# Where strip 0's windows and W1l's transposes stand in the opening of a GNN kernel

## The diff under test

In `first_plan`, T 2 and 3 move from behind strip 1's U pieces to behind strip 2's X pieces (places 8 and 9 of the 24 in `rest`, where they had 6 and 7). The windows are spread over the first four fifths of the places: five for every four places, so that the last of the 25 stands behind place 19, where it stood behind place 23. The small matmuls keep their place numbers. VectorE makes batch 9 ahead of the load of the flag; batches 10, 11 and 12 follow one place earlier each in `finish_first`, and `take_slots(1)` stands ahead of the fourth `low_part` instead of the fifth.

```diff
             for s in range(1, HOIST):
-                rest += [("X", (s, 0)), ("X", (s, 1))] + [("U", (s, m)) for m in range(HT)]
-                if s == 1:
+                rest += [("X", (s, 0)), ("X", (s, 1))]
+                if s == 2:
                     rest += [("T", 2), ("T", 3)]
+                rest += [("U", (s, m)) for m in range(HT)]
             rest += [("T", k) for k in range(4, WBANKS)]
             after = {8: [("M", 0)], 10: [("P", 0)], 11: [("S", 0)], 12: [("D", 0)], 13: [("O", 0), ("S", 1)],
                      15: [("L", 0), ("S", 2)], 17: [("J", 0), ("S", 3)], 19: [("S", 4)], len(rest) - 1: [("R", 1)]}
             for i, piece in enumerate(rest):
                 plan.append(piece)
                 plan += after.get(i, [])
-                until = 2 + (WPS - 2) * i // (len(rest) - 1)
+                until = min(WPS, 2 + (WPS - 2) * 5 * i // (4 * (len(rest) - 1)))
                 plan += [("W", k) for k in range(made, until)]
                 made = until
@@
             dve.wait_ge(odd_summed, 1)
             V.tensor_copy(flag, bank[DEG][0:1, AT_ODD:AT_ODD + 1]).then_inc(flag_ready, 1)
 
+            hot_batch(0, 9)
+
             def finish_first():
                 join_rows(1)
                 for c in range(NSPLIT):
-                    if 9 + c < batches_in(0):
-                        hot_batch(0, 9 + c)
-                    if c == 4:
+                    if c < 3:
+                        hot_batch(0, 10 + c)
+                    elif c == 3:
                         take_slots(1)
                     dve.wait_ge(high_ready, c + 1)
                     low_part(x_in[0:T, c * XC:(c + 1) * XC, :], c * XC, XC, 0)
```

## What the kernel has to compute

```python
def sage_conv(x, edge_index, Wl, bl, Wr):
    src, dst = (edge_index[0], edge_index[1])
    msg = x[src]
    agg = jax.ops.segment_sum(msg, dst, num_segments=N_NODES)
    cnt = jax.ops.segment_sum(jnp.ones((edge_index.shape[1],), x.dtype), dst, num_segments=N_NODES)
    agg = agg / jnp.maximum(cnt, 1.0)[:, None]
    return agg @ Wl.T + bl + x @ Wr.T
h = jax.nn.relu(sage_conv(x, edge_index, W1l, b1l, W1r))
out = sage_conv(h, edge_index, W2l, b2l, W2r)
result = _layernorm(x + out, axis=-1)      # x: 3125 x 256, hidden 512, 53125 edges sorted by dst
```

## Baseline

| what | before |
|---|---|
| time, median of 3 runs | 531.45 us (530.66 to 534.27) |
| the profiled execution: time, span | 531.27 us, 529.4 us |
| TensorE (PE) busy over the span | 503.7 us (95%) |
| VectorE (DVE), ScalarE (ACT), GpSimd (POOL) busy | 256.6, 166.7, 47.1 us |
| PE busy, 28 to 34 us | 5.64 of 6.00 us, granted clock 1.00 |
| PE busy, 34 to 42 us | 5.89 of 8.00 us, granted clock 0.79 |
| PE busy, 42 to 50 us | 8.00 of 8.00 us, granted clock 1.00 |
| PE busy, 50 to 60 us | 6.69 of 10.00 us, granted clock 1.00 |
| PE busy, 60 to 72.5 us | 10.02 of 12.50 us, granted clock 1.00 |
| PE busy, 72.5 to 529.4 us | 449.33 of 456.90 us, granted clock 1.00 |
| PE's share of the chain that ended last | 86% |

### Its profile

How to read it: one execution, slowest core, us unless ns; L and a number is a source line. 1 busy time by engine, 2 the same in 40 slices (tenths; PEclk the granted TensorE clock), 3 DMA queues, 4 the chain that set the end, 5 groups by cost and what they waited for, 6 DMA issues and landing times.

```text
span 529.4 us, 6738 instructions
## 1 busy us (share of the span) xinstructions
PE 503.7 (95%) x2619; PEld 286.0 (54%) x2619; DVE 256.6 (48%) x567; ACT 166.7 (31%) x312; POOL 47.1 (9%) x40
## 2 busy tenths in 40 slices
PE   3888789999999999999999999999999999999995
PEld 3554455445544544554445444545966666666665
DVE  4775666647754865576465344301142264233232
ACT  2357743432243334334423332211233032111111
POOL 5601103001200400030001000100000000000000
PEclk9989999999999999999999999999999999999999
DMA  6581181018231200210030003000549623211111
GB/s 161 109 196 27 34 341 69 0 31 297 58 152 45 71 0 21 75 31 1 23 94 1 0 19 81 19 10 25 142 128 334 238 75 90 59 50 43 55 39 40
DMA packets 23711, 43.45 MB, mean 82 GB/s; under 512 B 3280, under 2 KB 20810, under 8 KB 22907
## 3 DMA queue, kind: packets, MB, share of 16 engines
q1 hardware_dynamic: 21713, 41.53, 26.5%
q0 software_dynamic: 896, 0.90, 0.8%
q10 hardware_dynamic: 1066, 0.53, 0.3%
HBM read 24.85 MB, written 18.10 MB: 81 GB/s over the span
## 4 chain that ended last, share of the span: by engine, by line
PE 86%; DMA 6%; DVE 3%; ACT 3%; issue 1%; SPq 1%; POOL 0%; ACTq 0%; DVEq 0%
PE bank L1199 85%; DMA counts<-in_L_gnn_W1l 3%; DMA work<-z_rows 1%; ACT parts L1077 1%; DMA counts<-in_dst,counts 1%; ACT counts L1084 1%; DVE work L779 1%; DMA counts<-in_dst 1%; SPq L464 1%; DVE counts L801 1%; DVE parts L786 1%; DMA work<-in_src,chunk_index 0%; ACT counts L1062 0%; PE bank L1363 0%; ACT counts L1070 0%
## 5 line engine op out<-in xcount | busy, mean ns | idle before, releaser
L1199 PE MATMUL bank<-counts 128*128 128x500 f32 (+3 forms) x450 | 188.7, 551 | 4.1 <-ACT counts L1070 2.9
L1199 PE MATMUL bank<-counts,parts 125*128 125x500 f16 (+1 forms) x700 | 144.9, 351 | 1.3 <-ACT counts L1084 1.3
L779 DVE TENSOR_TENSOR work<-work 128x1024 f16<-128x1024 f16 (+4 forms) x164 | 108.5, 708 | 68.9 <-PE bank L1199 68.9
L1199 PE MATMUL bank<-parts,counts 125*125 125x512 f16 (+1 forms) x650 | 135.6, 371 | 0.9 <-DVE parts L786 0.9
L1084 ACT CAST counts<-bank 128x500 f16<-128x500 f32 (+1 forms) x157 | 89.5, 576 | 126.6 <-PE bank L1199 126.5
L1199 PEld LDWEIGHTS bank<-parts,counts 125*125 125x125 f16 x650 | 87.3, 136 | 49.2 <-DVE parts L786 1.8
L1199 PEld LDWEIGHTS bank<-counts 128*128 128x128 f32 (+1 forms) x450 | 75.7, 188 | 58.0 <-issue 48.6
L1199 PEld LDWEIGHTS bank<-counts,parts 125*128 125x128 f16 x700 | 61.5, 97 | 56.2 <-issue 2.9
L1199 PEld LDWEIGHTS bank<-work 128*128 128x128 f16 x625 | 48.3, 100 | 57.6 <-issue 39.1
L1199 PE MATMUL bank<-work 128*128 128x125 f16 x625 | 61.4, 222 | 3.5 <-ACT counts L1084 2.1
L1011 DVE SCALAR_TENSOR_TENSOR work<-bank,udegree,work 125x256 f32<-125x256 f32 x25 | 12.1, 483 | 77.0 <-PE bank L1199 55.0
(11 more groups left out here) (110 smaller groups left out, 210.9 us busy)
## 6 DMA issues: line engine op xcount, KB each, us to landing
counts_strips<-counts SPq DMA_DIRECT2D x2, 3125.0 KB, 12.8
counts<-counts_strips SPq DMA_DIRECT2D x1, 6250.0 KB, 22.1
z_rows<-counts SPq DMA_DIRECT2D x25, 120.0 KB
work<-z_rows SPq DMA_DIRECT2D x5, 600.0 KB
work<-residual_rows SPq DMA_DIRECT2D x25, 120.0 KB
out_dram<-work SPq DMA_DIRECT2D x25, 120.0 KB
xs<-in_x SPq DMA_DIRECT2D x6, 480.0 KB
residual_rows<-xs SPq DMA_DIRECT2D x5, 480.0 KB
```

The lines of the kernel that those rows point to most:

```text
L779: return V.tensor_tensor(hot[:, at % 2, 0:pairs, :, 0:r], each, mine, ALU.is_equal)
L1199: return M.matmul(o, a, b, start=start, stop=stop)
```

## Measured

Change in run time: +1.2%.

The changed kernel takes 538.12 us (median of 4 runs, 535.56 to 541.57); the kernel before, with a fourth run, 532.46 us (530.66 to 534.27). The ratio is 1.012, with a 95% interval of 1.0079 to 1.0161: slower by 1.2%, where 532.8 us was predicted.

A forecast was written before the change was run, and what follows sets the result against it. TensorE was taken to set the end, with only its idle time in the head able to change. The terms -2.0 - 1.2 + 2.1 + 1.1 - 0.5 + 1.5 + 0.5 gave +1.5 us: 532.8 us, range 530.0 to 535.0.

The forecast's parts named there:

- TensorE bounds the kernel and only its time in the head can change: After 72.5 us TensorE is busy 449.33 of 456.90 us; only its idle time in the head can move that stretch's start.
- the wait for strip 1's first batch: At strip 1's first window: its batch comes behind one more low_part, about 0.5 us lost.
- Removing the wait for W1l: In the head: the 2.02 us wait for W1l and the half-clock stretch behind it go, 2.0 us gained.
- a wait of 2.1 us as lost at M: At place 8: TensorE comes near 36.8 us, degrees are read at 38.33 us; 2.1 us idle, clock likely falling again.
- The waits for batches 5 and 6: At windows 10 to 12, running ahead of VectorE: 1.1 us more, less 0.5 us of work done ahead.
- that for batch 8: At window 16, now right behind D, for which batch 8 waits: about 1.5 us lost.
- The end of the head: Last four places lose their windows, where TensorE waits for batches and ScalarE's casts: 1.2 us gained of some 3.4 us.
- The strongest way to the other side: VectorE keeps up, with no new wait at M and window 16; both gains stand, about 528.5 us.
- both gains: In the head: 2.0 us at the wait for W1l and 1.2 us at the tail.

## Afterwards

### Why the prediction was wrong

The forecast was 532.8 us, 1.4 us over the kernel before, from a sum of idle times on TensorE in the head. The kernel took 538.1 us, slower by 1.2% (0.8 to 1.6%).

The main cause is the faster pace of strip 0's windows on TensorE's list, above all in its early half: windows stand ahead of the batches of tables that VectorE can have ready, TensorE waits 0.7 to 1.7 us for each of four, and behind such waits its granted clock fell to 0.50. With the pace and VectorE's order changed but the transposes left in their old place the kernel took 537.95 us, all of the loss; with VectorE's order alone 533.44 us and with the transposes moved alone 531.69 us, neither different from before beyond its interval. With the pace of before kept up to place 13 of the list the changed kernel took 534.46 us. The pace without VectorE's new order was not run.

Step by step:

- That TensorE bounds the kernel and only its time in the head can change was right, nearly: the changed kernel's trace is 5.7 us longer from the first window to the end, of which 4.7 lie in the head and 1.0 behind it; 0.68 of that is the wait for strip 1's first batch (forecast 0.5).
- Removing the wait for W1l was counted as 2.0 us gained, and a wait of 2.1 us as lost at M, the transpose of the maxima of x, which needs the degrees. With the transposes moved alone the two waits were 0.22 us (from 2.02) and 2.16 us, and the time was unchanged. This pair was right. What the forecast didn't say is why the second wait must come: VectorE takes the degrees behind a piece of x whose transfer lands at 34.2 to 34.7 us in every trace with an early opening.
- The waits for batches 5 and 6 were put at 1.1 us and measured 1.84 us; that for batch 8 at 1.5 us and measured 1.71 us. A wait for batch 9, 0.66 us, was not seen. Right in kind, 1.6 us too small in all.
- The end of the head was counted as a gain of 1.2 us, because windows leave the last four places. This failed in its sign. TensorE had waited for no batch there, only for ScalarE's casts, 1.13 and 1.35 us, and of that nothing was saved: the last transposes of the weights now stand back to back, each needs ScalarE's copy of the one before the last, and ScalarE is behind with its pieces of `parts`. TensorE waited 2.27 us for the copy of T 4 and 3.0 us in all in that stretch (3.5 us in the second trace), and T 6, T 7 and the first `parts` matmuls behind it lost another 1.1 us at half clock.
- The step that failed most is how the sum prices a wait. New waits were put in at their idle time alone, and the slower clock behind them at nothing, though at M the forecast expected the clock to fall. In the changed kernel the granted clock was 0.50 in three stretches instead of one: a product of W1r and x took 3.43 us instead of 1.9, another 3.17 us, and T 6 and T 7 1.97 us. With the same waits filled with products that are kept nowhere, so that the clock stayed at 1.00 through the head and no dependency changed, the kernel took 534.45 us instead of 538.38 us. So the half clock costs the changed kernel about 3.9 us (by medians, and by the traces from M on). The kernel before pays for it too, some 1.7 us by its rows, and was not run with its waits filled; so of the loss of 6 us between 2.2 and 3.9 us is the clock. The rest is left to idle time.

The strongest way to the other side was that VectorE keeps up and both gains stand, at about 528.5 us (the two gains taken alone from 531.3 us give 528.1 us). The rows of before already spoke against it: the degrees were read at 38.33 us, while TensorE would come to M near 36.8 us.

Open: with the faster pace only behind place 13 the kernel was still 2.3 us slower than before. It waited 2.2 us at M and 2.0 us for the copy of T 4, and behind these waits a U product took 2.94 us and the first `parts` matmuls 4.79 us (1.9 and 3.55 us at full clock); how the 2.3 us divide was not run. Nor was an order tried in which M, whose wait only moves as the list is, comes later.

### What to carry to other kernels

- In a list that several engines walk in order, putting a piece earlier pays only if its producer is ahead at that place. Read from the trace when each batch became ready, and walk the whole list against these times, to the last place. Here a saved wait of 2.0 us came back as 2.16 us at the next piece that hung on a late transfer.
- Price a wait of 1 to 2 us on TensorE at more than its length: look at the matmuls that come behind it. At half clock a group of four small transposes lost 0.4 us here, a group of four long fp32 products 1.2 to 1.5 us.
- To tell idle time from the clock, fill the waits with matmuls that are kept nowhere and leave the dependencies alone. Here that gave back 3.9 us.
- Line up two traces at a point that both reach for the same reason. From the first window on, a late opening hid waits for transfers and made the gain of the filled waits look like 2.7 us; from M on it was 3.9 us, as by the medians.

### What the runs showed of the hardware

- Waits that look alike did not always bring the clock down. U (3, 0), a product of W1r and x, stood behind waits of 0.66 and 0.94 us in the changed kernel and took 3.17 and 3.19 us in two executions. With the same pace and the transposes in their old place it stood behind the same two waits and took 1.94 us. With VectorE's order alone, a wait of 1.50 us for W1l and one of 0.76 us at M left U (2, 0) at 1.95 us. So the price of a wait can't be read from one trace.
- In the opening of both traces of the changed kernel the matmuls took almost twice their time from 12.7 to 23.5 us (a U product 3.70 instead of 1.94 us), and the granted clock of the records is 1.00 there, as in this row of the first one (busy time by window):

```profile
12.00:16.00 4.00, 3.34 (x5) 1.38 (x5) 2.44 (x6) 0.57 (x1) 1.07 (x2) 1.00 0.03 5
```

  The durations double there as they do at half clock, but the column doesn't show it; check it against durations in an opening. The Trainium skill ("TensorE: Matmul & The Clock Gate", section "What's actually happening") says of the start of a kernel that the number of slow matmuls varies from run to run. The traces here fit that and don't prove it: the first window came at 22.7 to 23.7 us in six traces, each of another kernel with the same list up to there, and at 27.3 and 27.4 us in the two of the changed kernel.
